# A new order for the opening stage, and TensorE's sums of GpSimd's groups placed ahead of a wait

### Which function is being tuned?

```python
def step(h, xz):                      # block 1, 196 tokens
    h_zrn = h @ Wh.T + bh
    x_z, x_r, x_n = jnp.split(xz, 3, axis=-1)
    h_z, h_r, h_n = jnp.split(h_zrn, 3, axis=-1)
    z = sigmoid(x_z + h_z); r = sigmoid(x_r + h_r)
    ncand = tanh(x_n + r * h_n)
    h_new = (1.0 - z) * ncand + z * h
    return (h_new, h_new)
...
def step(h, inp):                     # block 2, four directions, 16 states
    u_t, d_t, B_t, C_t = inp
    dA = jnp.exp(d_t[..., None] * As)
    h = h * dA + (d_t * u_t)[..., None] * B_t[:, :, None, :]
    y = jnp.einsum('bkcn,bkn->bkc', h, C_t)
    return (h, y)
...
x = x + _L0_conv_ref(_gn(x), Wx, bx, Wh, bh, Wp)      # xz = _gn(x) @ Wx.T + bx, out = hs @ Wp.T
x = x + _L1_conv_ref(_gn(x), ...)     # in_proj, 3x3 conv, silu, scan, layer norm, gate, out_proj
```

### Which lines change?

In the opening:
- the weights are loaded in another order (recurrent r and z, input r, recurrent n, input z and n), and the parameter loads move from ScalarE's queue to the end of SyncE's
- the inverse deviation is computed by ScalarE as exp(-0.5 ln v) instead of by GpSimd's power
- the normalisation of x moves: the first third stays on VectorE, the other two go to ScalarE (GpSimd had the second, VectorE the third)
- VectorE takes the maxima of the weights after the statistics, and no longer between their steps
- GpSimd's memsets come before its wait for the biases
- ScalarE scales the recurrent weights between its copies of the last four input projection tiles, and no longer ahead of all of them; the twelve small copies into `bc_w` move into the recurrence steps

In the scan stage TensorE sums a group that GpSimd read out two places later as before, but ahead of its wait for VectorE and of the spread of the next C, and GpSimd reads group 5 (not 2) of the fourth pass and group 1 (not 2) of the fifth.

```diff
-POOL_READS = ((), (), (), (2,), (2,), (2,), (), (1, 3, 5, 7, 9))
+POOL_READS = ((), (), (), (5,), (1,), (2,), (), (1, 3, 5, 7, 9))
...
@@ SyncE
-            sp.dma_start(wx_sb[:, R_GATE, :, :], wx[:, R_GATE, :, :]).then_inc(s[f"wx_in{R_GATE}"], 16)
-            for g in GATES:
-                sp.dma_start(wh_sb[:, g, :, :], wh[:, g, :, :]).then_inc(s[f"wh_in{g}"], 16)
-            for g in (Z_GATE, N_GATE):
-                sp.dma_start(wx_sb[:, g, :, :], wx[:, g, :, :]).then_inc(s[f"wx_in{g}"], 16)
+            for weights, g in ((wh, R_GATE), (wh, Z_GATE), (wx, R_GATE), (wh, N_GATE), (wx, Z_GATE), (wx, N_GATE)):
+                tile, name = (wh_sb, "wh") if weights is wh else (wx_sb, "wx")
+                sp.dma_start(tile[:, g, :, :], weights[:, g, :, :]).then_inc(s[f"{name}_in{g}"], 16)
+            for dst, src in (
+                    (par01[:, :], par[0:128, :]), (par2[0:64, :], par[128:DI, :]), (par2[64:128, :], par[128:DI, :]),
...
@@ GpSimd
-            pool.wait_ge(s["biases_loaded"], 32)
-            pool.tensor_tensor(rz_bias[:, :], bx_sb[:, 0:2 * KC], bh_sb[:, 0:2 * KC], ALU.add).then_inc(s["rz_bias_ready"], 1)
-
-
-            pool.wait_ge(s["gavg_step"], 4)
-            pool.wait_ge(s["a_gn"], 9)
-            pool.tensor_tensor(grstd[:, :], gsum[:, :], neg_half[:, :], ALU.pow).then_inc(s["a_rstd"], 1)
-
-            for c in range(B, 2 * B):
-                if c == B:
-                    pool.wait_ge(s["a_rstd"], 1)
-                pool.tensor_scalar(xn[:, c, :], x_sb[:, c, :], gmean[:, c:c + 1], grstd[:, c:c + 1], ALU.subtract, ALU.mult
-                    ).then_inc(s["xn_ready1"], 1)
-
             for q in range(2):
                 pool.memset(pad01[q][:, :, :], 0.0).then_inc(s["pad_zero"], 1)
                 pool.memset(pad2[q][:, :, :], 0.0).then_inc(s["pad_zero"], 1)
             pool.memset(avg[:, :, :], 0.0).then_inc(s["avg_step"], 1)
             pool.memset(sel[:, :, :, :], 0.0).then_inc(s["sel_step"], 1)
+            pool.wait_ge(s["biases_loaded"], 32)
+            pool.tensor_tensor(rz_bias[:, :], bx_sb[:, 0:2 * KC], bh_sb[:, 0:2 * KC], ALU.add).then_inc(s["rz_bias_ready"], 1)
+            pool.wait_ge(s["gavg_step"], 4)
...
@@ VectorE
-            weights_max(R_GATE)
             dve.wait_ge(s["a_g1"], 1)
...
-            weights_max(Z_GATE)
             dve.wait_ge(s["a_g2"], 1)
             dve.tensor_scalar(in_tiles(gsum[:, :]), of_group(7), 1.0 / T, EPS, ALU.mult, ALU.add
                 ).then_inc(s["a_gn"], 1)
 
+            dve.wait_ge(s["a_rstd"], 2)
+            dve.scalar_tensor_tensor(x_shift[:, :], gmean[:, :], -1.0, grstd[:, :], ALU.mult, ALU.mult).then_inc(s["x_shift_ready"], 1)
+            weights_max(R_GATE)
+            for c in range(B):
+                dve.tensor_scalar(xn[:, c, :], x_sb[:, c, :], gmean[:, c:c + 1], grstd[:, c:c + 1], ALU.subtract, ALU.mult
+                    ).then_inc(s["xn_ready0"], 1)
+            weights_max(Z_GATE)
             weights_max(N_GATE)
...
-            dve.wait_ge(s["a_rstd"], 1)
-            normalised(0)
             dve.wait_ge(s["wmax_row"], 1)
             dve.tensor_reduce(wmax_all[:, :], ps[0:1, 4, 128:256], AXIS.X, ALU.max).then_inc(s["wmax_step"], 1)
-            normalised(2)
...
@@ ScalarE
-            act.preload_act_table_set("sigmoid_and_others")
+            act.preload_act_table_set("natural_log_exp_and_others")
...
+            act.wait_ge(s["a_gn"], 9)
+            act.activation(grstd[:, :], gsum[:, :], ACT.Ln).then_inc(s["a_rstd"], 1)
+            act.wait_ge(s["a_rstd"], 1)
+            act.activation(grstd[:, :], grstd[:, :], ACT.Exp, scale=-0.5).then_inc(s["a_rstd"], 1)
+            act.wait_ge(s["x_shift_ready"], 1)
+            for k in (1, 2):
+                for c in range(k * B, (k + 1) * B):
+                    act.activation(xn[:, c, :], x_sb[:, c, :], ACT.Identity, scale=grstd[:, c:c + 1], bias=x_shift[:, c:c + 1]
+                        ).then_inc(s[f"xn_ready{k}"], 1)
+            act.preload_act_table_set("sigmoid_and_others")
...
             act.wait_ge(s["rz_bias_ready"], 1)
+            HIGH_AFTER = (5, 6, 7)
             for j in range(XTILES):
+                if j in HIGH_AFTER:
+                    if j == HIGH_AFTER[0]:
+                        act.wait_ge(s["wscale_step"], 7)
+                    high_part(HIGH_AFTER.index(j))
                 keep_xproj(j)
...
@@ ScalarE, in recurrence step t
                 if t % KC == KC - 1 and XTILES + t // KC < XTILES * len(XCHUNKS):
                     keep_xproj(XTILES + t // KC)
+                elif t // KC * 2 + t % KC < len(BC_COPIES):
+                    place_bc_weights(t // KC * 2 + t % KC)
...
@@ TensorE, in the scan stage
                         if g == 0:
                             pe.wait_ge(s["parts_ready"], P + 1)
+                        if read_by_pool(G - 2):
+                            pe.wait_ge(s["pool_readout"], pool_reads(G - 1))
+                            reduce(st, g - 2)
                         if not opening:
                             pe.wait_ge(s["readout_ready"], dve_reads(G))
                         if not read_by_pool(G):
...
-                            if read_by_pool(G - 2):
-                                pe.wait_ge(s["pool_readout"], pool_reads(G - 1))
-                                reduce(st, g - 2)
                             if not read_by_pool(G - 1):
                                 reduce(*((st, g - 1) if g else ((st - 1) % K4, GRP - 1)))
```

More of the change, by code:

```diff
@@ L162, in build @@
         gsum_b = sb("gsum_b", [128, B])
+        x_shift = sb("x_shift", [128, SEQ])
         gmean = sb("gmean", [128, SEQ])
@@ L253, in build @@
             "a_exp", "a_capped", "bcw_step", "centring_step", "skip_step",
-            "st_done", "a_gn", "a_g1", "a_g2", "a_rstd", "xn_ready0", "xn_ready1", "xn_ready2",
+            "st_done", "a_gn", "a_g1", "a_g2", "a_rstd", "x_shift_ready", "xn_ready0", "xn_ready1", "xn_ready2",
             "wmax_step", "wmax_row", "wmax_spread", "wscale_step", "w_high", "w_low",
@@ L322, in build @@
         block = ctx.enter_context(nc.Block())
+        STAGE = K4 * (R + 2 * N)
         PARAM_LOADS, LATE_LOADS, FACTOR_STEPS, AVG_STEPS = 6, 8, 17, 10
@@ L331, in _ @@
                 sp.dma_start(x_sb[:, cols, :], x_seq[:, cols, :]).then_inc(s[f"x_in{k}"], 16)
-            sp.dma_start(wx_sb[:, R_GATE, :, :], wx[:, R_GATE, :, :]).then_inc(s[f"wx_in{R_GATE}"], 16)
-            for g in GATES:
-                sp.dma_start(wh_sb[:, g, :, :], wh[:, g, :, :]).then_inc(s[f"wh_in{g}"], 16)
-            for g in (Z_GATE, N_GATE):
-                sp.dma_start(wx_sb[:, g, :, :], wx[:, g, :, :]).then_inc(s[f"wx_in{g}"], 16)
+            for weights, g in ((wh, R_GATE), (wh, Z_GATE), (wx, R_GATE), (wh, N_GATE), (wx, Z_GATE), (wx, N_GATE)):
[3 more added lines that the diff above has]
+                    (par01[:, :], par[0:128, :]), (par2[0:64, :], par[128:DI, :]), (par2[64:128, :], par[128:DI, :]),
+                    (stage[:, 0:STAGE], xproj[0:128, :]), (stage[0:64, STAGE:2 * STAGE], xproj[128:DI, :]),
+                    (stage[64:128, STAGE:2 * STAGE], xproj[128:DI, :])):
+                sp.dma_start(dst, src).then_inc(s["params_in"], 16)
             sp.wait_ge(s["dt_w_clear"], 1)
@@ L998, in _ @@
         def _(act):
-            n56 = K4 * (R + 2 * N)
             for dst, src in ((bx_sb[:, :], bx), (bh_sb[:, :], bh)):
                 act.dma_start(dst, src).then_inc(s["biases_loaded"], 16)
[L1002 to L1006, removed]
-            act.preload_act_table_set("sigmoid_and_others")
+            act.preload_act_table_set("natural_log_exp_and_others")
             act.wait_ge(s["biases_loaded"], 32)
@@ L1013, in _ @@
                                ).then_inc(s["bias_in"], 1)
[L1014 to L1020, removed]
-                    dst = bc_w[rows, :, bc, tile, 0:96].rearrange("p k (q m) -> p k q m", q=3)[:, :, :, N * img:N * img + N]
-                    act.activation(dst, src[:, :, R + N * bc:R + N * bc + N].unsqueeze(2).broadcast_to([rn, K4, 3, N]), ACT.Copy
-                                    ).then_inc(s["bcw_step"], 1)
-                act.activation(bc_w[rows, :, img, tile, 96:96 + R], src[:, :, 0:R], ACT.Copy).then_inc(s["bcw_step"], 1)
@@ L1027, in _ @@
-            act.wait_ge(s["wscale_step"], 7)
-            for g in GATES:
+            act.wait_ge(s["a_gn"], 9)
[7 more added lines that the diff above has]
+                        ).then_inc(s[f"xn_ready{k}"], 1)
@@ new lines, in _, with place_bc_weights @@
+            act.preload_act_table_set("sigmoid_and_others")
+            BC_COPIES = [(rows, tile, img, col, bc) for rows, tile, img, col in (
+                (slice(0, 128), 0, 0, 0), (slice(0, 128), 1, 1, 0), (slice(0, 64), 2, 0, STAGE), (slice(64, 128), 2, 1, STAGE))
+                for bc in range(3)]
+            def place_bc_weights(n):
+                rows, tile, img, col, bc = BC_COPIES[n]
+                if n == 0:
```

(10 more changed lines are left out.)

### What did one profiled run look like?

One profiled execution on the slowest core, in us unless ns is written; L12 is line 12 of the kernel. 1 busy time (PEld: TensorE's weight loads), 2 busy tenths in 40 slices (PEclk: granted clock), 3 DMA queues, 4 the chain that ended last, 5 costly groups with the idle time before them and its releaser, 6 DMA issues.

```text
span 820.8 us, 32238 instructions; the slowest of 8 cores (814.2 to 820.8 us)
## 1 busy us (share of the span) xinstructions
PE 679.4 (83%) x13466; PEld 557.1 (68%) x13466; DVE 555.4 (68%) x1605; ACT 431.6 (53%) x1779; POOL 397.5 (48%) x629
## 2 busy tenths in 40 slices
PE   0788888888888888888889986888887789887688
PEld 0688777787777777787777774646555457564456
DVE  5855555555555555555556653899999898999972
ACT  1444444444444444444443332586878777778752
POOL 2766531222211222222221211289999898899970
PEclk9999999999999999999999986989999999999989
DMA  8200000000000000000000000288556463644520
GB/s 254 75 4 4 4 4 4 4 4 3 4 4 4 4 5 4 4 4 4 4 4 4 4 3 2 56 210 212 168 161 170 158 176 120 193 111 157 139 68 30
DMA packets 10406, 52.26 MB, mean 64 GB/s; under 512 B 2356, under 2 KB 4500, under 8 KB 7316
## 3 DMA queue, kind: packets, MB, share of 16 engines
q1 hardware_dynamic: 9364, 49.87, 21.3%
q10 hardware_dynamic: 896, 0.33, 0.2%
HBM read 48.49 MB, written 1.71 MB: 61 GB/s over the span
## 4 chain that ended last, share of the span: by engine, by line
PE 49%; DVE 19%; issue 11%; ACT 9%; POOL 9%; DMA 1%; SPq 0%; POOLq 0%; ACTq 0%; DVEq 0%
PE ps L1395 19%; PE ps L1403 14%; DVE arena L951 12%; PE ps L1422 6%; POOL arena L601 5%; DVE h_parts L838 5%; ACT h_terms L1064 4%; PE ps L1561 3%; ACT h_factors L1062 2%; PE ps L1438 2%; DMA arena<-wh 1%; PE ps L1488 1%; ACT ps L1193 1%; PE ps L1377 1%; POOL arena L610 1%
## 5 line engine op out<-in xcount | busy, mean ns | idle before, releaser
L1395 PE MATMUL ps<-h_parts,wh_parts 128*128 128x24 f16 x4704 | 215.3, 184 | 57.1 <-DVE h_parts L838 56.6
L1395 PEld LDWEIGHTS ps<-h_parts,wh_parts 128*128 128x128 f16 x4704 | 160.9, 96 | 95.6 <-DVE h_parts L838 95.6
L527 POOL TENSOR_SCALAR h_terms<-h_terms 128x12 f32<-128x12 f32 x196 | 49.8, 254 | 335.0 <-DVE h_terms L840 335.0
L1403 PE MATMUL ps<-h_parts,wh_parts 128*128 128x32 f16 (+1 forms) x4704 | 192.4, 180 | 0.0
L951 DVE TENSOR_TENSOR_SCAN arena<-ps,arena 128x392 f32<-128x392 f32 (+1 forms) x134 | 172.9, 1315 | 2.3 <-ACT ps L1193 0.9
L1561 PE MATMUL ps<-arena,ident 128*128 128x196 f32 (+1 forms) x512 | 154.1, 439 | 10.4 <-POOL arena L610 6.3
L1403 PEld LDWEIGHTS ps<-h_parts,wh_parts 128*128 128x128 f16 x4704 | 159.6, 96 | 0.0
L1056 ACT ACTIVATE n_factors<-ps 128x12 f32<-128x12 f32 x196 | 37.6, 192 | 212.1 <-DVE ps L799 212.1
L799 DVE TENSOR_TENSOR_SCAN ps<-rz_factors,ps 128x36 f32<-128x36 f32 (+1 forms) x392 | 85.6, 224 | 87.6 <-PE ps L1403 86.7
L1561 PEld LDWEIGHTS ps<-arena,ident 128*128 128x128 f32 x512 | 90.5, 200 | 38.9 <-issue 15.6
L972 DVE TENSOR_TENSOR arena<-arena,ps 128x784 f32<-128x784 f32 x88 | 85.4, 971 | 15.0 <-PE ps L1551 12.3
(11 more groups left out here) (225 smaller groups left out, 1070.9 us busy)
## 6 DMA issues: line engine op xcount, KB each, us to landing
wh_parts<-b_by_state SPq DMA_DIRECT2D x8, 1568.0 KB, 8.2
arena<-b_by_image SPq DMA_DIRECT2D x16, 784.0 KB, 10.6
wx_sb<-b_by_state SPq DMA_DIRECT2D x7, 1568.0 KB, 7.9
wx_sb<-wx SPq DMA_DIRECT2D x3, 576.0 KB, 15.4
arena<-wh SPq DMA_DIRECT2D x3, 576.0 KB, 13.1
z_input<-c_by_state SPq DMA_DIRECT2D x4, 392.0 KB
x_sb<-x_seq SPq DMA_DIRECT2D x3, 392.0 KB, 6.4
c_second<-c_by_state SPq DMA_DIRECT2D x3, 392.0 KB
```

The source lines that it names most:

```text
L1395: pe.matmul(copies(t, gate, m, LOW_COPIES)[:, :, :, S_HIGH], wh_parts[:, 1, gate, k, m * 128:(m + 1) * 128], h_parts[:, k * B:(k + 1) * B, ...
L1403: mm = pe.matmul(copies(t, gate, m, n)[:, :, :, S_LOW:S_HIGH + 1], wh_parts[:, 0, gate, k, m * 128:(m + 1) * 128], h_parts[:, k * B:(k + 1 ...
```

### How long did it take before?

| | |
|---|---|
| time, median of 3 runs | 822.47 us (821.65 to 829.7) |
| the profiled execution's own time | 822.53 us |
| its span on the slowest core | 820.8 us |
| spans of the 8 cores | 814.2 to 820.8 us |
| busy: TensorE, VectorE, ScalarE, GpSimd | 679.4, 555.4, 431.6, 397.5 us |
| VectorE's waits from 510 us on for C spread by TensorE | 12.3 us in 9 waits, longest 2.8 |

### What was predicted before the run?

The prediction took the opening to be bounded by GpSimd's last z split (37.62 us) and the scan by VectorE's waits for TensorE; about 4.3 us from the scan, 6.5 to 7 with the opening, gave 816 us, range 811.5 to 821.

### Faster or slower?

New time over old: 0.9896, so faster.

The kernel after took 813.9 us (median of 4 runs, 813.0 to 815.0), against 822.25 us of the kernel before (4 runs, one more than ahead of the prediction; 821.65 to 829.7). The ratio is 0.9896, with a 95% interval of 0.9875 to 0.9917: 1.0% faster, and whether it is more or less than 1% stays open.

| | before | after |
|---|---|---|
| the profiled execution's own time, us | 822.53 | 815.0 |
| span of the slowest core; all 8 cores, us | 820.8; 814.2 to 820.8 | 813.3; 807.4 to 813.3 |
| busy TensorE, VectorE, ScalarE, GpSimd, us | 679.4, 555.4, 431.6, 397.5 | 675.9, 547.5, 436.2, 392.5 |
| first recurrence step starts, mean of 8 cores, us | 37.4 | 33.7 |
| recurrence | 459.9 | 459.0 |

A forecast was written before the change was run, and what follows sets the result against it.

The forecast's parts named there:

- 2.5 us in the opening: Opening, up to the first recurrence step: projection starts near 22 us, recurrence near 35 instead of 37.62 us, 2.5 us gained.
- the scan's share: Scan stage: 2.2 and 1.5 us from the new groups, perhaps 0.3 to 0.8 from the earlier sum, about 4.3 us together.
- GpSimd's slow normalisation: Opening: the input projection, about 11 us of TensorE work, stood still until GpSimd's normalised channels came, then for ScalarE's weight scaling.
- strongest way to a slower kernel: Opening: moved memsets hold VectorE's statistics, losing 1.5 us; with TensorE waiting 4 us for GpSimd, 828 us; slower had chance 0.05.
- collisions of a double sum: Scan stage, fourth and fifth passes: VectorE's 2.65 and 2.00 us waits follow back-to-back sums; new groups gain 2.2 and 1.5 us.
- the earlier sum: Scan stage: fills TensorE's wait where GpSimd is done; perhaps 0.3 to 0.8 us in sixth pass and end, nothing in last pass.

### Why was the prediction right, and which of its reasons were not?

The forecast was 816 us, within 811.5 to 821, from about 2.5 us in the opening and 4.3 us in the scan stage. Measured were 813.9 us against 822.25, ratio 0.9896 (0.9875 to 0.9917). The direction, the range and the size of the scan's share came out. One term was too small, and the reason given for the scan's share was only in part the cause. Most of the chance, 0.67, was put on a gain within 1%; 1.0% lies at that border.

**Main cause.** The 8.35 us come from two parts of about the same size, one in each stage. The scan stage's part alone, put into the kernel before, took 816.65 against 822.31 us (ratio 0.9947, 0.9929 to 0.9965), 4.4 us less by the ratio, with the opening unchanged; its main cause is that TensorE's clock falls less often: from the third pass on a core had 3.5 low stretches (times in which the granted clock is at the lower of its two levels) before, and 1.8 with that part. The rest is the opening: the first recurrence step started at 33.7 instead of 37.4 us (means of 8 cores), while the scan stage took 263.7 us with the new opening and 263.9 us without it. The new opening was not run alone, so its share of the time is a difference: 2.8 us by the medians (816.65 to 813.9), 4.2 us by the ratios.

**The opening: the mechanism was right, the term too small (2.5 us forecast, 3.7 measured).** The forecast let the input projection start near 22 us and take 11 us. It started at 20.95 us on the slowest core, and ran its first 42 matmuls in 7.63 us without the slow beginning (ten in 2.63 us) of before. Two things add up. The weights' scale was computed at 22.1 instead of 24.5 us (starts, means of 8 cores): the maximum over the three weights was there 0.8 us sooner, and the way from it to the scale shrank from 4.4 to 2.9 us, because VectorE no longer normalises eight sequences between its steps. With the parameter loads alone put back in front, the first step came 0.9 us later, so the loads that were moved out of the way are worth about that much. The other part is ScalarE's order: with it alone undone the step came 1.4 us later (35.1 us). The scale's 2.4 us and this 1.4 us make up the 3.7 us within their rounding. GpSimd's slow normalisation, which the forecast also named as a stop, was hidden behind ScalarE's scaling in the kernel before: by its trace the projection's third tile started at 28.7 us, once ScalarE had scaled the weights and copied the first tile out. That is read from the trace; no run moved the normalisation alone.

**The memsets: no danger and no gain.** The forecast's strongest way to a slower kernel was that the memsets, moved ahead, would hold VectorE's statistics as they had held a tensor_scalar for 7.29 us. With the memsets alone moved, the statistics took 0.30 us each under a running memset, the first step stayed at 37.5 us and the time at 822.25 against 822.31 us. Nor had the 7.29 us cost much where they were: they stood on two of eight cores, and over five traced kernels with that opening the cores with them came from the weights' scale to the first step only 0.2 us later than the others (13.26 against 13.05 us). The Trainium skill, "SBUF — State Buffer", section "Who interferes with whom", has VectorE contend with GpSimd for the shared ports only in its two-port modes, which tensor_scalar can enter, or with two inputs in SBUF against GpSimd's reads. The 7.29 us and the undisturbed statistics both fit that.

**The scan stage: the size was right (4.3 us forecast; 4.1 in the traces, 4.4 in the time), the reason was only in part right.** The forecast read two waits of VectorE, 2.65 and 2.00 us, as collisions of a double sum with the gate projection and with the centring, priced their removal by the new groups at 3.7 us, and gave the earlier sum 0.3 to 0.8 us. Alone, the new groups gave 0.5% (ratio 0.995) and the earlier sum gave 0.5% too (0.9946), with the wait of 2.00 us gone on all cores in each; together they gave 0.5% (0.9947). They cure one cost. The step that failed is the pricing of these waits by place alone: the eight matmuls that the forecast read as two sums in a row of 4.35 us take 2.82 us where the granted clock stays at 1.00. It shows on two cores of the kernel before: after the same idle time of 1.87 us, the same eight matmuls took 4.52 us on core 1, where the granted clock fell (0.56 over two microseconds), and 2.82 us on core 4, where it stayed at 1.00. VectorE's wait behind them was 2.00 and 0.30 us. Behind each group that GpSimd reads, TensorE has nothing to sum, stands still, and then makes two sums at once. With useless matmuls put into that idle time and the order of all other work kept, the double sum kept its place, took 2.82 us, the wait was 0.3 us on all 8 cores, and the kernel became 0.37% faster (0.9963, 0.9949 to 0.9977). The change gets there by splitting the double sum or by moving it: low stretches of the clock from the third pass on were 1.4 per core with the new groups alone, 0.9 with the earlier sum alone and 1.8 with both, where two executions with the scan stage of before had 3.5 and 2.3.

How much of the scan's 4.1 us is clock and how much is place can be bounded by cores alike in clock. Cores of the kernel before with one low stretch in the scan took 263.5 us, and cores of the kernel after with one took 262.6 to 262.7 us: 0.8 to 0.9 us for the place. The two low stretches lie in different passes and do not cost quite the same. The one before, in the sixth pass, goes with waits of 0.67 and 0.34 us that no core of the kernel with useless matmuls has; a core of the kernel with both scan parts and no low stretch took 261.4 us, 1.3 us less than those of the kernel after with one. Set against each other without any, that makes about 1.0 us for the place (262.4 against 261.4 us, the first an estimate from 263.4 less the two waits). The rest, about 3 us, is fewer low stretches: 3.5 per core before and 1.6 after, counted from the third pass on in the trace's record of the granted clock. That split is rough, since another execution with the same scan stage as before had 2.3 per core and took 265.6 us for the stage in the mean, not 267.8. The time is that of the slowest of eight cores, so it follows the core that meets the most of them: 268.5 to 270.5 us of scan on the six such cores before, never more than 264.3 us after.

**What stays open.** Why the clock falls on one core and not on another after the same idle time is not settled here. Nor is why it still falls in the last pass on most cores of the kernel after: behind an idle time of 2.44 us, eight matmuls took 4.59 us on a core of the kernel with both scan parts and 2.90 us on a core of the kernel with the earlier sum alone.

### What carries over to other kernels?

A wait behind a slow engine has two factors, how much work stands in the way and at what clock it runs: compare the same instruction on several cores before you put the wait down to its neighbours. Two remedies for one idle stretch do not add, so run each alone before you sum them. In an opening, follow the one scalar that everything needs (here the weights' maximum) and take every independent instruction out from between its steps; then place the long scaling where the engine would wait anyway.

### What did the runs show of the hardware?

- The granted clock fell behind idle stretches of TensorE as short as 1.87 us, on 6 of 8 cores of one execution and 3 of 8 in another of the same scan stage, and the eight matmuls behind them then took 4.52 instead of 2.82 us.
- Useless matmuls (1.07 us of them) in such a stretch made the whole kernel 0.37% faster.
- A bf16 memset of GpSimd (5.21 us) did not slow bn_stats on VectorE, but six memsets in a row held three small tensor_scalar for over 7 us, on 15 of 40 cores. On these the first memset began 0.11 us before the last of the three, on the other 25 it began 0.24 us behind it, and that one took 0.37 us.
- GpSimd's subtraction of 128x136 values took 0.45 us alone, and 1.44 to 1.49 us beside VectorE's scalar_tensor_tensor. In the kernel after, this contention with the low halves of the weights is on the path to the first step: GpSimd's last split instruction releases it, with 2.39 us of idle time on TensorE ahead.
